# The order of the steps of the last part on four engines, written anew

**Trace summary.** How to read it: one execution, slowest core, us unless ns; L and a number is a source line. 1 busy time by engine, 2 the same in 40 slices (tenths; PEclk the granted TensorE clock), 3 DMA queues, 4 the chain that set the end, 5 groups by cost and what they waited for, 6 DMA issues and landing times. The chain is left out here.

```text
span 3048.9 us, 79455 instructions
## 1 busy us (share of the span) xinstructions
PE 2736.2 (90%) x28849; PEld 2005.3 (66%) x28849; DVE 2595.8 (85%) x6995; ACT 2382.7 (78%) x6038; POOL 1097.5 (36%) x1760
## 2 busy tenths in 40 slices
PE   6999999999999669979999997976789999999997
PEld 4666666666666459957777775332667777777776
DVE  4899999999999436469999995798499999999996
ACT  3899989999999524447777773588499999999995
POOL 1344444444444223345555541000034444444441
PEclk8999999999999779989999996998899999999998
DMA  1012111111111021101111111000300000000000
GB/s 50 27 35 62 52 37 36 35 32 37 34 30 38 11 64 48 45 21 34 34 34 34 35 34 32 1 0 0 106 10 16 16 16 16 16 16 16 16 16 9
DMA packets 177634, 91.21 MB, mean 30 GB/s; under 512 B 46339, under 2 KB 174021, under 8 KB 177251
## 3 DMA queue, kind: packets, MB, share of 16 engines
q1 hardware_dynamic: 171716, 76.85, 9.4%
q0 software_dynamic: 4096, 8.40, 0.8%
q10 hardware_dynamic: 1440, 0.90, 0.1%
HBM read 43.73 MB, written 42.36 MB: 28 GB/s over the span
## 5 line engine op out<-in xcount | busy, mean ns | idle before, releaser
L2336 DVE TENSOR_TENSOR th<-tf 128x2048 f32<-128x2048 f32 (+1 forms) x256 | 574.2, 2244 | 6.6 <-ACT cg L2139 6.6
L2168 ACT ACTIVATE th<-th 128x2048 f32<-128x2048 f32 (+1 forms) x256 | 481.4, 1882 | 0.6 <-DVE th L2336 0.6
L652 ACT ACTIVATE probf<-probf,colf 128x128 f32<-128x128 f32 x1024 | 313.2, 393 | 0.0
L2116 POOL TENSOR_SCALAR colf<-colf 128x1 f32<-128x1 f32 x64 | 134.8, 2107 | 441.1 <-DVE colf L2317 441.1
L2230 PE MATMUL p_rho<-th,late_w_row 128*32 128x128 f32 x8064 | 277.1, 276 | 4.0 <-ACT th L2168 3.8
L2230 PEld LDWEIGHTS p_rho<-th,late_w_row 128*32 128x32 f32 x8064 | 208.4, 109 | 28.5 <-ACT th L2168 5.5
L1765 PE MATMUL acc<-xnT_all,wT 128*128 128x512 f32 x384 | 181.8, 626 | 29.5 <-DVE tmax L1957 13.2
L2179 ACT ACTIVATE tl<-tf 128x128 f32<-128x128 f32 x640 | 199.6, 391 | 0.0
L656 ACT COPY probTf<-fp 128x1024 f32<-128x1024 f32 x128 | 129.5, 1012 | 44.9 <-PE fp L800 44.9
L800 PE MATMUL fp<-ident,probf 128*128 128x128 f32 x1024 | 141.5, 283 | 24.9 <-ACT ygf L659 21.8
L1765 PEld LDWEIGHTS acc<-xnT_all,wT 128*128 128x128 f32 x384 | 73.6, 198 | 135.4 <-issue 83.4
(11 more groups left out here) (435 smaller groups left out, 8556.7 us busy)
## 6 DMA issues: line engine op xcount, KB each, us to landing
rows<-zeros SPq DMA_DIRECT2D x64, 256.0 KB, 2.4
cxT<-in_ctxT SPq DMA_DIRECT2D x128, 38.5 KB, 1.9
xb<-rows SPq DMA_DIRECT2D x67, 64.0 KB, 1.8
rows<-yb SPq DMA_DIRECT2D x67, 64.0 KB, 1.6
x<-in_x SPq DMA_DIRECT2D x64, 64.0 KB, 1.8
x_mid<-x SPq DMA_DIRECT2D x64, 64.0 KB, 1.5
z<-x_mid SPq DMA_DIRECT2D x64, 64.0 KB
x_next<-z SPq DMA_DIRECT2D x64, 64.0 KB, 1.5
```

The costliest lines, as they stand in the source:

```text
L652: last = nc.scalar.activation(scores, scores, ACT.Exp, bias=colf[s][:, 16 + HALF * hf + h:17 + HALF * hf + h])
L2116: nc.gpsimd.tensor_scalar(c[:, 8:9], c[:, 7:8], LN_EPS, None, ALU.add).then_inc(pool_done, POOL_L.did(f"{p}.eps", e))
L2168: nc.scalar.activation(b, b, ACT.Tanh).then_inc(act_done, ACT_L.did(f"t{c}.tanh", e))
L2336: nc.vector.tensor_tensor(th[i % NT][:, 0:shape[1], :], tf[s][:, CHUNK[n]:CHUNK[n + 1]].unsqueeze(2).to_broadcast(shape), tf[s][:, FEAT:FE ...
```

**Old kernel.**

| | before |
|---|---|
| median of 3 runs | 3046.34 us |
| the profiled execution's own span | 3048.9 us |
| PE busy | 2736.2 us (90%) |
| DVE busy | 2595.8 us (85%) |
| ACT busy | 2382.7 us (78%) |
| POOL busy | 1097.5 us (36%) |

**Reference program.**

```python
x = x + _L3_xattn_ref(_layernorm(x), mask, ctx, q_masks, Ws, W, w, b, Wcw, bcw, Wcb, bcb)
    h = tanh((ctx @ Ws)[:, None, :, :] + (x @ W)[:, :, None, :] + b)      # 128 x 77 x 128 of an element
    rho = einsum('bftd,d->bft', h, w[:, 0]) + (1 - qm)[:, None, :] * NEG
    txt_h = softmax(rho) @ ctx
    out = tanh(txt_h @ Wcw.T + bcw) * x + tanh(txt_h @ Wcb.T + bcb)
x = x + _L3_ffn_ref(_layernorm(x), wg, W, b)
    probs = softmax(xt @ wg);  idx = argmax(probs)                         # 8 experts
    locations = cumsum(one_hot(idx)) - one_hot(idx)                        # place in the expert's list
    keep = one_hot(idx) * (locations < C)
    out = gate * (expert_idx(xt) + b[idx])                                 # where kept
```

**Change tried.** The four order texts of the last part are replaced. The step names are the same, and so are the functions that issue them, the waits, the tiles and the buffer counts. The texts decide which element each step handles in a turn and in what order each engine takes its steps; the values that the semaphores are waited for follow from them. The diff also deletes a class and eight tables that nothing uses.

```diff
 PE_D = """
-    r.rho0@2 f3.kT@5 r.rhoL@2 f3.g@5 r.rho1@2 f3.y@5 r.rho2@2 f3.T@4 r.rho3@2 p.gate@3 f3.route@4 x3.T s.sum@1
-    r.rhoT@2 x3.proj p.PT@2 f3.place@4
+    r.rhoT@3 r.rho1@2 f3.y@5 r.rho2@2 f3.T@4 r.rho3@2 p.PT@3 f3.route@4 s.sum@1 x3.T p.gate@3 r.rho0@1 f3.place@4
+    x3.proj f3.kT@4 r.rhoL@1 f3.g@4
 """
 ACT_D = """
-    x3.rho@3 f3.exp@5 tb.tanh@2 ts.tanh@2 x3.exp@3 t1.tanh@2 x3.shift@5 f3.kT@5 t2.tanh@2 x3.proj@1 t3.tanh@2
-    ta.tanh@1 x3.PT@3 f3.xT@4 t0.tanh@1 x3.xT x3.gate@3
+    x3.shift@5 t3.tanh@2 tb.tanh@1 x3.exp@3 f3.xT@4 t0.tanh@1 x3.PT@3 f3.exp@4 ta.tanh@1 ts.tanh@1 x3.gate@3 x3.xT
+    t1.tanh@1 f3.kT@4 x3.rho@2 x3.proj t2.tanh@1
 """
 DVE_D = """
-    f3.norm@5 x3.sum0@2 f3.out@6 x3.rden@4 x3.norm@1 x3.sum1@2 f3.nmax@5 x3.gb@4 x3.sum2@2 f3.rden@5 f3.eq@5 x3.nmax@3
-    f3.first@5 x3.x@4 f3.pick@5 f3.taken@5 f3.stats@4 x3.stats f3.keep@5 f3.aggr@4 x3.sum3@2 f3.xm@5 x3.aggr
+    x3.stats f3.xm@5 x3.aggr x3.nmax@3 x3.sum0@1 f3.norm@4 f3.out@5 x3.sum1@1 x3.rden@3 x3.norm f3.nmax@4 x3.sum2@1
+    f3.rden@4 f3.eq@4 x3.gb@3 f3.first@4 f3.pick@4 f3.taken@4 x3.x@3 f3.stats@3 f3.keep@4 x3.sum3@1 f3.aggr@3
 """
 POOL_D = """
-    x3.rstd@1 f3.eps@4 f3.rstd@4 x3.eps
+    f3.eps@4 f3.rstd@4 x3.eps x3.rstd
 """
```

More of the change, by code:

```diff
@@ L98, in go_through @@
             beside(name, e)
[L101 to L135, removed]
 F0_BEHIND = 2
```

**Outcome.** The kernel needs nearly the same time, 0.44% less.

| | before | after |
|---|---|---|
| median | 3046.66 us (8 runs, 3041.17 to 3049.95) | 3031.80 us (8 runs, 3025.10 to 3040.93) |
| ratio | | 0.9956, 95% interval 0.9942 to 0.9971 |
| span of the profiled execution | 3048.9 us | 3034.6 us |
| DVE, ACT, POOL busy | 2595.8, 2382.7, 1097.5 us | 2590.0, 2375.3, 1000.7 us |
| one turn of the last part (median) | 12.75 us | 12.57 us |

The change made the kernel faster by 0.44%, 13 us by the ratio.

A forecast was written before the change was run, and what follows sets the result against it. The prediction took the last part to be bound by ScalarE, with VectorE close behind. From 3046.3 us it took 1 us off for the ends and 0 for the turns: about 3045 us, range 3034 to 3059.

The forecast's parts named there:

- The kernel is bound by ScalarE: Last part, 2240 to 3000 us: ScalarE, busy 758.75 of 760 us, sets the pace, with VectorE close behind.
- An order can win only what is idle: 1.2 us of ScalarE: Last part: the same steps dealt out anew can gain only idle time, 1.2 us of ScalarE from 2240 to 3000 us.
- VectorE's 9 us being no use: Last part, 2240 to 3000 us: VectorE's 9 us of idle time can't be won while ScalarE sets the pace.
- Closely following neighbours are worth 0 to 3 us: Last part: how closely ScalarE's neighbouring steps follow each other moves the time 0 to 3 us either way over 64 turns.
- The ends change little, 1 us: Start and drain of the last part: lead nearly the same, drain chain keeps its steps; 1 us off for both.
- The way to the other side: Last part: fitting transposition, copy and broadcast beside the last sum might cost VectorE 0.2 us a turn, 13 us: 3059 us.

**Why the prediction was wrong.**

**The main cause.** A kernel 1 us faster was forecast; it became 13 us faster. A turn of the last part, that is the work for one element, fell from 12.75 to 12.57 us, 10.7 of the 13.3 us by which that part became shorter in the traces. The turn before was no engine's own work: it was the longest loop through several engines. VectorE's product for the experts (f3.xm) and its mean and variance of an element (x3.aggr) were followed by GpSimd's pow (x3.rstd), that by the normalisation (x3.norm), two large sums and the maximum for the softmax (x3.nmax) on VectorE, then by ScalarE's exp. TensorE's transposition of the probabilities (p.PT) waited for the exp, the places in the experts' lists (f3.place) came behind that transposition, VectorE's choice of what is kept (f3.keep) waited for the places, and the next f3.xm for the broadcast of that choice (f3.g). The new order does x3.aggr 5.1 us ahead of x3.norm in place of 2.9 us (starts 1.12 and 6.24 us, and 1.14 and 4.07 us, after f3.xm), and brings x3.nmax and the exp out of the stretch ahead of f3.place. With x3.aggr alone moved early in the old order, the turn is 12.65 us and the time 0.9970 (0.9953 to 0.9986) of the kernel before; with p.PT moved out from ahead of f3.place as well, 12.59 us and 0.9973 (0.9957 to 0.9988); with ScalarE's copy f3.kT put ahead of its step x3.shift too, 12.53 us and 0.9959 (0.9945 to 0.9973), against 0.9956 with the whole change. All these kernels do the same steps, so neither ScalarE's nor VectorE's own work takes more than 12.53 us in the old order. Not settled by a run of its own is what sets the 12.57 us of the new order; there VectorE waits only for its own results (0.12 and 0.11 us a turn) and ScalarE 0.06 us for VectorE's, which is read from the trace and was not tried.

**"The kernel is bound by ScalarE".** This step failed. It was taken from ScalarE's 758.75 busy us of 760, and from a timeline with no idle time. With one of ScalarE's ten small tanh a turn left out of the kernel before, 0.29 us, the turn stayed at 12.75 us and the time at 1.0005 (0.9990 to 1.0020) of the kernel before. Before the change ScalarE waited 0.10 us ahead of the copy of xfT, 0.09 us ahead of the exp and 0.04 us ahead of the gate; its own steps need about 12.5 us, with either order. The Trainium skill's "Perfetto Trace Analysis", section "Identifying the Most-Contended Engine", takes the engine of the highest occupancy as the one to optimize first. In the last part of this trace that is ScalarE (718.77 of 720 us), and the measurement decides: less work on it gave nothing.

**"An order can win only what is idle: 1.2 us of ScalarE".** This followed from the step before and failed with it. Waits shorter than the overlap of two records (0.08 us on VectorE, 0.10 us on ScalarE) leave no gap at all, and longer ones leave only the rest. On ScalarE they come to 0.23 us a turn before the change and 0.06 us after; the difference of 0.17 us is nearly all of the 0.18 us that the turn lost. That is over 10 us in 60 turns where 1.2 us had been counted.

**"VectorE's 9 us being no use".** Wrong too: VectorE was on the loop, with 0.38 us of short waits a turn (0.15 ahead of x3.norm, 0.15 ahead of f3.keep, 0.05 ahead of its output step f3.out, 0.03 ahead of f3.xm), its own steps needing 12.37 us. Besides, the profile hinted at more than one engine: the chain of waits of the kernel before, over the whole execution, gives three engines nearly equal parts. Of the kernel before:

```profile
PE 10%; DVE 9%; ACT 8%; issue 1%; DMA 0%; DVEq 0%; POOL 0%; SPq 0%; ACTq 0%
```

Of the kernel after:

```profile
ACT 21%; issue 3%; DVE 1%; PE 1%; ACTq 0%; DMA 0%; POOL 0%; SPq 0%; DVEq 0%
```

The chain of the kernel before jumps between three engines, where after the change it stays on one. That is a hint at a loop and no proof of one, and the engine on which a chain stays need not be the bound: after the change it stays on ScalarE, though VectorE waits for no other engine there.

**"Closely following neighbours are worth 0 to 3 us".** In the sum, all that the new order does to the turn counted as 0; it gave 10.7 us. ScalarE's neighbours were not the main cause: with its sequence untouched, moving one step on VectorE and one on TensorE took the turn to 12.59 us.

**"The ends change little, 1 us".** The direction was right, the size a little low: the last three copies of xfT come within 33.55 us in place of 35.72 us, 2.2 us, and the fill gives 0.3 us.

**The way to the other side.** It was feared that transposition, copy and broadcast ahead of the product for the experts would not fit beside the last sum, for 13 us. They fit: in the kernel after the product starts 0.08 us ahead of the end of the record before it.

**What to carry to other kernels.**

In a software pipeline where three engines are over 95% busy, measure the turn, then add up the distances from start to start of one engine's steps and compare each with the shortest that the same step shows elsewhere: what exceeds it is a wait, even where the rows show no gap. Follow each wait back until the loop closes, and give slack to the whole loop; freeing one wait inside it can lengthen the next: with f3.place issued ahead of p.PT and nothing else changed, the wait ahead of f3.keep shrank, and the turn took 12.84 us in place of 12.75. Before an engine is called the bound, take a little work from it: if the turn does not move, that engine is not what sets it.

**What the runs showed of the hardware.**

GpSimd's pow on a 128x1 column took 2.33 us in the kernel before and 0.57 us after, the same instruction on the same tile. By lines, within 2240 to 2960 us, the kernel before (count, busy us, mean ns, idle):

```profile
L2119 POOL TENSOR_TENSOR col<-col,minus_half 128x1 f32<-128x1 f32 x57 | 132.8, 2330 | 4.7
L2116 POOL TENSOR_SCALAR colf<-colf 128x1 f32<-128x1 f32 x57 | 123.6, 2168 | 383.5 <-DVE colf L2317 383.5
```

The kernel after:

```profile
L2026 POOL TENSOR_SCALAR col<-col 128x1 f32<-128x1 f32 x57 | 127.3, 2233 | 29.4 <-DVE col L2227 29.4
L2029 POOL TENSOR_TENSOR col<-col,minus_half 128x1 f32<-128x1 f32 x57 | 32.4, 569 | 4.8
```

In the traces the long ones run beside a large sum on VectorE and end just after it: the pow 0.42 us after the end of the sum (2527.73 and 2527.31 us), the addition of the epsilon 0.07 to 0.09 us after it. So a small GpSimd step that starts as such a sum starts or while it runs ends only behind it. One that starts a little ahead of a sum is not held: before the change the addition takes 0.22 us with the sum starting 0.06 us after it, and after the change the pow takes 0.57 us with a sum starting 0.27 us after it. With x3.aggr moved early and nothing else, the pow of x3 fell to 0.57 us: it then starts beside the end of VectorE's product f3.xm, 0.29 us ahead of the sum. The wait ahead of x3.norm, 0.15 us, was thus of VectorE's own making. The Trainium skill's page "SBUF — State Buffer", section "Who interferes with whom", says that a VectorE instruction with two SBUF inputs contends with a GpSimd instruction that reads SBUF. The traces agree: the sums have two inputs in SBUF and hold GpSimd up (2.2 to 2.3 us), f3.xm has one, its other being in PSUM, and the pow of the routed layer, which lies wholly beside it, takes 0.57 us. After the change it is the small addition of the epsilon that is held (2233 ns), where there are 2 us to spare.
